# Masking two of five attention units with a GpSimd select, in a post-norm transformer layer

### Which function is being tuned?

```python
x = _layernorm(x + attn(x))
x = _layernorm(x + ffn(x))
# attn
qkv = x @ w_qkv.T
...
q = _rms_norm(q, q_norm_w)
k = _rms_norm(k, k_norm_w)
q, k = _rope(q, k, cos, sin)
attn = jnp.einsum('bhqd,bhkd->bhqk', q, k) * scale
attn = jnp.where(causal, -jnp.inf, attn)
attn = jax.nn.softmax(attn, axis=-1)
out = jnp.einsum('bhqk,bhkd->bhqd', attn, v)
...
# ffn
probs = jax.nn.sigmoid(flat @ router_w.T)
scores, idx = jax.lax.top_k(probs, TOPK)
w = scores / (jnp.sum(scores, axis=-1, keepdims=True) + 1e-06)
```

### Which lines change?

The first and third unit of each group of five get no mask product. Their exponential runs on unmasked scores, and GpSimd then writes zeros into the upper triangle of the diagonal block of the probabilities; the values product waits for that as well. The router's weights are laid out so that one product gives the logits from both halves of the weights, 16 columns for 8, and VectorE adds the halves. For sequences from the third on, the q/k product that falls on the position of the first unit is issued ahead of that unit. The positions of the weight chunks, of the normalised rows, of two scatters and of two subtractions on VectorE are other ones.

```diff
--- before.py
+++ after.py
@@ -87,7 +87,7 @@
 AT = (32, 36)
 PROJ = (34, 38)
 NORMS = (35, 39)
-XN_ROWS = (38, 43)
+XN_ROWS = (40, 43)
 XN_ROWS_LAST = (37, 41)
 XN = (42, 48)
 LG = (52,)
@@ -95,7 +95,7 @@
 RANK = (56,)
 SCATTER = (58, 59, 61, 63)
 SCATTER_2 = (64, 66, 67, 68)
-SPACED = (58, 60, 64, 66)
+SPACED = (58, 63, 65, 66)
 SPACED_2 = (67, 68, 70, 72)
 STORE = (39, 43)
 STORE_XT = (43, 49)
@@ -103,8 +103,9 @@
 LOAD_XIN = (20,)
 LOAD_XT = (-51,)
 UNITS = tuple(range(NPOS))
-CHUNK_AT = 6
-CHUNK_GAP = 18
+SELECTED = (0, 2)
+CHUNK_POS = (10, 30, 50, 70, 90, 110, 130, 144)
+CHUNK_LOW = 2
 LATE_E = 1
 N_FIRST = 4
 EARLY_IN = 153
...
@@ -160,7 +161,7 @@
 
 def chunk_due(g):
 
-    return [k for k in range(len(CHUNKS)) if CHUNK_AT + k * CHUNK_GAP == g]
+    return [k for k in range(len(CHUNKS)) if CHUNK_POS[k] == g]
 
 
 def early_order():
...
@@ -729,6 +730,18 @@
                                      k[:, :, 0:HD].rearrange("p h (s d) -> p h s d", s=2)[:, :, ::-1, :]
                                      ).then_inc(S("nat_ready"), 1)
 
+                def zeroed(c, p):
+
+                    g, u = p // 5, p % 5
+                    pool.wait_ge(S("exp_done"), 20 * c + p + 1)
+                    if u == 4:
+                        part = prob[:, g % 2, :, 1024:1024 + P]
+                    else:
+                        part = prob[:, g % 2, u:u + 2, 0:P]
+                    pool.affine_select(out=part, in_=part, compare_op=ALU.is_ge, fill=0.0, base=0,
+                                       pattern=[[0, 4 if u == 4 else 2], [1, P]], channel_multiplier=-1
+                                       ).then_inc(S("zeroed"), 1)
+
                 def norms(c, u):
 
                     k = 2 * c + u + 1
@@ -787,6 +800,9 @@
                     for c, t in due(QN, g - 1):
                         if c >= 1:
                             nat_high(4 * c + t)
+                    for c, p in due(UNITS, g - 1):
+                        if p % 5 in SELECTED:
+                            zeroed(c, p)
                     for c, t in due(ROPE, g):
                         swap(4 * c + t)
                     for c, u in due(NORMS, g):
...
@@ -1024,7 +1040,7 @@
                                        ).then_inc(S("mc_free"), 1)
                     for c, _ in due(LG, g - 1):
                         act.wait_ge(S("top_ready"), 4 * (c + 1))
-                        act.activation(ex[:], mx[:, :, 0:2], ACT.Exp, scale=-1.0).then_inc(S("ex_ready"), 1)
+                        act.activation(ex[:], mx[:, :, 0:2], ACT.Exp, scale=-1.0 / RS).then_inc(S("ex_ready"), 1)
                     for c, _ in due(SPLIT_X, g):
                         if c >= 1:
                             act.wait_ge(S("xT_loaded"), 16 * (c + 1))
...
@@ -1269,7 +1285,8 @@
                 def chosen(c):
 
                     dve.wait_ge(S("lg_done"), c + 1)
-                    then(dve.tensor_scalar(lg[:].rearrange("p t e -> p (t e)"), mc[:, 0:NT * NE], 1.0 / RS, None, ALU.mult),
+                    then(dve.tensor_reduce(lg[:], mc[:, 0:2 * NT * NE].rearrange("p (t y e) -> p t e y", y=2, e=NE),
+                                           AX.X, ALU.add),
                          "mc_free", NTH["lg", c, 0] + 1)
                     for t in range(NT):
                         dve.max(mx[:, t, :], lg[:, t, :]).then_inc(S("top_ready"), 1)
@@ -1459,12 +1476,12 @@
                         weighed(c)
                     for c, _ in due(RANK, g):
                         ranked(c)
-                    for c, _ in due(SPLIT_X, g - 1):
+                    for c, _ in due(SPLIT_X, g - 3):
                         if c >= 1:
                             dve.wait_ge(S("xT_hi"), c + 1)
                             dve.tensor_tensor(xTh[:, c % 2, 1, :, :], xTf[:, :, :], xTh[:, c % 2, 0, :, :],
                                               ALU.subtract).then_inc(S("xT_lo"), 1)
-                    for k in chunk_due(g - 1):
+                    for k in chunk_due(g - CHUNK_LOW):
                         dve.wait_ge(S("chunk_hi"), k + 1)
                         dve.scalar_tensor_tensor(chunk_hl[:, k % 2, H:2 * H], chunk[k % 2], WS, chunk_hl[:, k % 2, 0:H],
                                                  ALU.mult, ALU.subtract).then_inc(S("chunk_lo"), 1)
@@ -1642,6 +1659,10 @@
                         return [(2 * g + u // 2, 3, 0), (2 * g + u // 2, 1, P)], (2, slice(0, 2 * P))
                     return [(2 * g, 2, 0), (2 * g + 1, 2, 256)], (2, slice(0, 512))
 
+                def ready_unmasked(p):
+
+                    return p % 5 in SELECTED and (p % 2 == 0 or (p - 1) % 5 in SELECTED)
+
                 def scores(b, p):
 
                     par = b % 2
@@ -1652,9 +1673,12 @@
                     for n, (pr, j, col) in enumerate(blocks(p)[0]):
                         for x in range(2):
                             rows = slice(64 * x, 64 * x + 64)
-                            pe.matmul(slot[:, 512 * x + col:512 * x + col + T - P * j],
+                            last = pe.matmul(slot[:, 512 * x + col:512 * x + col + T - P * j],
                                       stk[rows, par, 1, pr, P * j:P * j + P],
-                                      stk[rows, par, 0, pr, P * j:T], start=(n == 0), stop=False, skip_group_check=True)
+                                      stk[rows, par, 0, pr, P * j:T], start=(n == 0),
+                                      stop=p % 5 in SELECTED and n == len(blocks(p)[0]) - 1, skip_group_check=True)
+                            if n == len(blocks(p)[0]) - 1 and x == 1 and ready_unmasked(p):
+                                last.then_inc(S("unit_ready"), 1)
 
                 def masked(p):
 
@@ -1666,12 +1690,13 @@
                         else:
                             out = out.rearrange("p (i q) -> p i q", q=P)
                         last = pe.matmul(out, ident_b[:], mask_b[:, 0:diag[0], :], start=False, stop=True, skip_group_check=True)
-                    last.then_inc(S("unit_ready"), 1)
+                    last.then_inc(S("unit_ready"), 2 if p % 2 == 0 and (p + 1) % 5 in SELECTED else 1)
 
                 def attended(c, g):
 
                     s = 4 * c + g
                     pe.wait_ge(S("exp_done"), 5 * (s + 1))
+                    pe.wait_ge(S("zeroed"), len(SELECTED) * (s + 1))
                     if g == 0:
                         pe.wait_ge(S("ma_free"), NTH["v", c, 1] + 1)
                     if s >= 1:
@@ -1788,6 +1813,11 @@
                         last.then_inc(S("y_done"), 1)
 
                 def step(g):
+                    for c, t in due(QK, g):
+                        if c >= 2 and position(QK, c, t) % NPOS == 0:
+                            pe.wait_ge(S("xT_lo"), c + NT)
+                            pe.wait_ge(S("ma_free"), NTH["qk", c, t])
+                            product(qk_bank(c, t), c, t, slice(0, 2 * D)).then_inc(S("qk_done"), 1)
                     for c, p in due(UNITS, g):
                         if p == 0:
                             pe.wait_ge(S("ma_free"), NTH["tq", c, NT - 1] + 1)
@@ -1796,10 +1826,13 @@
                             for k in (p, p + 1):
                                 scores(c, k)
                             for k in (p, p + 1):
-                                masked(k)
+                                if k % 5 not in SELECTED:
+                                    masked(k)
                     for c, t in due(TR, g):
                         stacked(c, t)
                     for c, t in due(QK, g):
+                        if c >= 2 and position(QK, c, t) % NPOS == 0:
+                            continue
                         if c >= 1:
                             pe.wait_ge(S("xT_lo"), c + NT)
                             if c >= 2 or t >= 2:
@@ -1837,11 +1870,12 @@
                         rows_turned(mc, xnh[:, c % 2], u).then_inc(S("xnT_done"), 1)
                     for c, _ in due(LG, g):
                         pe.wait_ge(S("mc_free"), max(NTH["lg", c, 0], NTH["xn", c, 1] + 1))
-                        four = [(x, y, k) for k in range(DC) for x in range(2) for y in range(2)]
+                        both_halves = [(x, k) for k in range(DC) for x in range(2)]
                         for t in range(NT):
-                            for n, (x, y, k) in enumerate(four):
-                                last = pe.matmul(mc[:, t * NE:(t + 1) * NE], xnT[:, t // 2, x * DC + k, t % 2, :], wrout[:, y, k, :],
-                                                 start=(n == 0), stop=(n == len(four) - 1))
+                            for n, (x, k) in enumerate(both_halves):
+                                last = pe.matmul(mc[:, 2 * t * NE:2 * (t + 1) * NE], xnT[:, t // 2, x * DC + k, t % 2, :],
+                                                 wrout[:, k, :, :].rearrange("p y e -> p (y e)"),
+                                                 start=(n == 0), stop=(n == len(both_halves) - 1))
                         last.then_inc(S("lg_done"), 1)
```

(8 more changed lines are left out.)

### What did one profiled run look like?

How to read it: one execution, slowest core, us unless ns; L and a number is a source line. 1 busy time by engine, 2 the same in 40 slices (tenths; PEclk the granted TensorE clock), 3 DMA queues, 4 the chain that set the end, 5 groups by cost and what they waited for, 6 DMA issues and landing times.

```text
span 941.4 us, 26124 instructions
## 1 busy us (share of the span) xinstructions
PE 882.9 (94%) x9049; PEld 699.4 (74%) x9050; DVE 583.6 (62%) x1206; ACT 613.7 (65%) x1061; POOL 428.9 (46%) x602
## 2 busy tenths in 40 slices
PE   4778999999999979999999999999999999999997
PEld 1444556565556647888888999998999989898886
DVE  8653778988989747783554544444444432437976
ACT  4678988888988867343665555556655454666774
POOL 5342454778868627571234434344434344512311
PEclk8789999999999999999999999999999999999999
DMA  5120231415312256467883122121212111238751
GB/s 178 68 90 1 68 102 52 145 45 158 114 47 100 100 203 217 147 224 275 261 269 111 56 68 68 46 73 51 68 48 76 46 58 48 76 118 284 229 168 56
DMA packets 67601, 108.56 MB, mean 115 GB/s; under 512 B 7648, under 2 KB 45920, under 8 KB 67392
## 3 DMA queue, kind: packets, MB, share of 16 engines
q1 hardware_dynamic: 50144, 73.12, 23.9%
q10 hardware_dynamic: 10896, 16.40, 6.0%
q0 software_dynamic: 6480, 17.97, 5.3%
HBM read 64.48 MB, written 42.98 MB: 114 GB/s over the span
## 4 chain that ended last, share of the span: by engine, by line
PE 63%; POOL 11%; issue 8%; ACT 8%; DVE 6%; DMA 2%; another core or an unknown queue 1%; ACTq 0%; DVEq 0%; POOLq 0%; SPq 0%
PE yb L1916 24%; PE hb L1897 24%; ACT prob L884 4%; PE pv_bank L1681 3%; PE hb L1747 3%; POOL rsum L712 2%; PE tr L1767 1%; POOL xg_rows L753 1%; POOL rsum L709 1%; PE slot L1655 1%; POOL nat L727 1%; POOL vv L736 1%; DMA rs<-resid 1%; PE yb L1784 1%
## 5 line engine op out<-in xcount | busy, mean ns | idle before, releaser
L1056 ACT ACTIVATE hf<-hb,b 128x256 f32<-128x256 f32 (+1 forms) x392 | 154.6, 453 | 197.1 <-PE hb L1897 173.8
L1897 PE MATMUL hb<-xgT,wts 128*128 128x256 f16 (+1 forms) x1872 | 213.3, 263 | 1.9 <-ACT hf L1056 1.6
L1916 PE MATMUL yb<-wts,hh 128*128 x1704 | 210.6, 273 | 0.7 <-DVE hh L1485 0.6
L1485 DVE TENSOR_TENSOR hh<-hf,hh 128x1024 f16<-128x1024 f32 (+1 forms) x98 | 119.0, 1217 | 132.2 <-ACT hh L1061 107.3
L1897 PEld LDWEIGHTS hb<-xgT,wts 128*128 x1872 | 181.2, 98 | 21.3 <-issue 1.6
L819 POOL DMA_INDIRECT y_tok<-yb,dest x71 | 78.2, 1101 | 226.4 <-DVE yb L1497 209.6
L1916 PEld LDWEIGHTS yb<-wts,hh 128*128 128x128 f16 x1704 | 166.3, 98 | 19.7 <-DVE hh L1485 1.0
L884 ACT ACTIVATE prob<-slot 128x1024 f32<-128x1024 f32 x160 | 156.5, 1042 | 36.4 <-PE slot L1668 34.3
L1061 ACT ACTIVATE hh<-hf 128x1024 f16<-128x1024 f32 (+1 forms) x98 | 97.6, 996 | 3.1
L753 POOL DMA_INDIRECT xg_rows<-xnh,sl_i x64 | 74.9, 1170 | 15.4 <-issue 13.1
L1681 PE MATMUL pv_bank<-prob,vst 128*32 128x512 f32 (+3 forms) x1024 | 75.6, 436 | 0.5 <-ACT prob L884 0.5
(11 more groups left out here) (250 smaller groups left out, 1438.4 us busy)
## 6 DMA issues: line engine op xcount, KB each, us to landing
wts<-in_w_all SPq DMA_DIRECT2D x27, 512.0 KB
wts<-y_tok SPq DMA_DIRECT2D x32, 256.0 KB, 4.8
xg<-xg_rows ACTq DMA_DIRECT2D x30, 264.0 KB
xTf<-in_xT SPq DMA_DIRECT2D x8, 512.0 KB
stage<-in_w_all SPq DMA_DIRECT2D x8, 512.0 KB
w_split<-chunk_hl SPq DMA_DIRECT2D x8, 512.0 KB, 3.0
xin<-in_x SPq DMA_DIRECT2D x8, 512.0 KB
resid<-y SPq DMA_DIRECT2D x16, 256.0 KB
```

The costliest lines, as they stand in the source:

```text
L1056: act.activation(hf[:, c, 0:size], hb[c // 2][:, (c % 2) * TT:(c % 2) * TT + size], ACT.Relu, bias=bias, scale=1.0 / WS).then_inc(S("relu_ ...
L1485: dve.tensor_tensor(hh[:, par, 1, cs, 0:size], hf[:, cs, 0:size], hh[:, par, 0, cs, 0:size], ALU.subtract).then_inc(S("h_lo"), 1)
L1897: ins = pe.matmul(hb[hc // 2][:, (hc % 2) * TT:(hc % 2) * TT + size], weights(e, c, w, hc * P, P), xgT[:, par, x * DC + c, 0:size], start= ...
L1916: ins = pe.matmul(bank, hh[:, par, x, hc, P * j:P * j + P], weights(e, DC + hc * D // CH, w, hc * D % CH, D), start=(n == 0), stop=(n == H ...
```

### How long did it take before?

| | before |
|---|---|
| median of 3 runs | 939.65 us (939.44 to 940.9) |
| the profiled execution's own time | 943.1 us |
| its span in the profile | 941.4 us |
| granted TensorE clock, mean | 0.985 |
| TensorE (PE) matmuls busy | 882.9 us, 94% |
| ScalarE (ACT) busy | 613.7 us, 65% |
| VectorE (DVE) busy | 583.6 us, 62% |
| GpSimd (POOL) busy | 428.9 us, 46% |
| mask products (L1668), 320 | 53.4 us of busy time |
| exponentials (L884), 160 of 128x1024 | 156.5 us, 1042 ns each |

### Did it help?

New time over old: 0.9963, so close to no change.

| | before | after |
|---|---|---|
| median | 940.9 us | 937.33 us |
| ratio to before | | 0.9963, 95% interval 0.9952 to 0.9974 |
| the profiled execution's own time | 943.1 us | 935.8 us |
| its span in the profile | 941.4 us | 934.1 us |
| TensorE matmuls busy | 882.9 us | 870.6 us |

The kernel became faster by 0.37%, 3.6 us between the medians, about half of the 6.5 us that were forecast. The medians are over 17 executions each, and the ratio leaves out two outliers, one of the kernel after in the slow state (952.9 us at a granted clock of 0.94, where 1.00 is 2.4 GHz) and one of the kernel before (1505.2 us). The two profiled executions differ by more than the medians do, 7.3 us, so the profiles serve to place gains and losses, and the medians to size them.

The account below looks back on a forecast made before the run. The prediction took TensorE's issue time to bound the attention stage; 1.9 us saved in each of six steady sequences would give 11 us, of which it took a bit over half, 6.5 us, for 933.0 us, range 927 to 941.

Parts of the forecast that it names:

- the even spread of the chunks: Weight chunk splits on VectorE in the attention stage: only spread evenly, with no gain counted for it.
- TensorE's issue time sets the pace: Attention stage, steady stretch: TensorE, busy 39.2 of 41 us per sequence, has little idle time and sets the pace.
- its 1.9 us each: TensorE savings per attention sequence from masks, logits and the earlier q/k product; six steady sequences would give 11 us.
- VectorE gains nothing to do: VectorE in the attention stage, busy 37.3 of 41 us: no added work, chunk splits only spread evenly.
- The values product should seldom wait: TensorE's values product comes two or more positions after GpSimd's select, so it should seldom wait for it.
- The rival of the forecast: In-order GpSimd: selects waiting for exponentials delay swaps and duplication, 0.6 us each; some 957 us; chance of slower 0.15.
- the single terms on TensorE: Per attention sequence: masks 0.9 us, logits 0.4 us, and the moved q/k product filling a 0.64 us wait.
- The masks of a pair: Four mask products on TensorE take 0.34 us; dropping two short ones saves about 0.11 us, 0.9 us a sequence.
- the logits: 32 logit products on TensorE, 0.87 us, become 16 of double width, about 0.44 us: 0.4 us saved.
- the 0.64 us wait of a sequence's first scores: TensorE's scores wait for ScalarE's stack copy; the q/k product moved ahead can fill these 0.64 us.
- The select: Eight GpSimd selects of 128x256 per sequence, estimated at 0.4 to 0.8 us each, 3 to 6.5 us per sequence.

### Why the forecast gain came only by half

Measured were 937.33 us against 940.9 before, ratio 0.9963; forecast were 933.0 us, 6.5 us under the 939.65 us measured then, in a range of 927 to 941, and faster. "Three steady sequences" are the fourth to the sixth of the eight; in them TensorE's granted clock (1.00 is its upper level, 2.4 GHz) was 0.99 to 1.00 but for the one kernel noted.

**The direction was right, but not through what the forecast built on, and so in part by luck.** The main cause of the outcome: the GpSimd selects cost the kernel 8.9 us (the kernel after takes 937.3 us, and 928.4 us with the selects left out and those units unmasked), while the mask products that they replace are worth 4.45 us (932.85 us with all masks on TensorE again). The select is a net loss of 4.5 us; put alone on the kernel before, it made that slower by 3.5 us (944.4 against 940.9). The gain of the whole comes from the rest of the change, which without the select brings 8.1 us (932.85 against 940.9). In three steady sequences that rest brings only 1.7 us (120.2 against 121.9). One part of it was measured, with the selects in the kernel: with the weight chunks at their old positions the kernel after takes 940.9 us, 3.6 us more. The forecast gave the even spread of the chunks nothing. The shares of the merged logits, the q/k product issued earlier, and the other positions were not separated.

**The step that failed: "TensorE's issue time sets the pace".** The forecast read TensorE's 39.2 busy of 41 us as a bound. In the steady sequences it is none: with the masks off TensorE and no select in their place, it worked 3.0 us less in three sequences, and these took 120.5 us against 120.2 with the masks. The six steady sequences in which the forecast placed its 1.9 us each became 1.4 us longer instead (a third of 126.1 less 121.9, from the three in the table). What goes with the length of three steady sequences is VectorE's busy time, for 280 instructions (278 in the kernel before with the select alone, whose clock was 0.97 there):

| kernel | VectorE busy | TensorE busy | GpSimd busy | three sequences |
|---|---|---|---|---|
| all masks on TensorE, rest of the change | 109.4 us | 115.6 us | 97.5 us | 120.2 us |
| two of five units unmasked, no select | 109.7 us | 112.5 us | 97.4 us | 120.5 us |
| before | 110.1 us | 115.8 us | 93.4 us | 121.9 us |
| after, chunks at old positions | 113.0 us | 114.4 us | 104.6 us | 125.0 us |
| before with the select alone | 114.6 us | 116.0 us | 102.9 us | 126.1 us |
| after | 115.4 us | 113.3 us | 105.2 us | 126.1 us |
| selects on another tile, no one waits | 115.5 us | 113.7 us | 105.4 us | 126.2 us |
| after, three scatters later | 108.3 us | 112.4 us | 104.1 us | 121.5 us |

In the first seven the length less VectorE's time is 10.7 to 12.0 us, whatever TensorE does. In the last one it is 13.3 us, as TensorE then waits 7.3 us for GpSimd's copies. GpSimd's whole load does not set the length: with 104.1 us of it the last kernel is 4.5 us shorter than the kernel after.

That VectorE is the engine that binds is read from this table and is not shown; no run made VectorE faster by itself. One more row speaks for it: the waits of VectorE that the profile lists are 5.6 us in the kernel after and 5.6 us with all masks on TensorE, so the 5.9 us between them lie in its instructions and not in its waits. Against VectorE alone speaks the chain of releases that the profile follows back. Over these sequences of the kernel after it runs mostly over GpSimd (POOL), the scatters with 17.5% and the selects with 10.0%, though GpSimd itself waits 13.9 us there for VectorE. The waits of VectorE and of GpSimd in the kernel after, and the chain:

```profile
DVE y L1249 <- PE mb L1864: 3.0, 3, 1.0
DVE rsum L1197 <- POOL rsum L713: 2.6, 3, 0.9
POOL vv L749 <- DVE vv L1268: 10.9, 3, 3.6
POOL nat L728 <- DVE nat L1222: 3.0, 3, 1.0
by line: issue 25.9%; POOL xg_rows L766 17.5%; POOL prob L741 10.0%; POOL rsum L713 7.6%; POOL nat L721 7.0%; POOL rsum L710 6.6%; POOL vv L749 6.1%; POOL nat L728 6.0%; POOL y L794 4.7%; POOL nat L729 4.3%; POOL vv L753 1.8%; POOL xnh L762
```

Whether VectorE or the two of them in turn set the pace stays open; that TensorE does not is shown.

**The step "VectorE gains nothing to do" failed with it.** It gained no instruction, and 5.3 us per three sequences over before, 6.0 us over the kernel with all masks back, which is 0.25 us on average for each of 24 selects. This is no fixed price: with the selects kept and three of GpSimd's row scatters moved behind them, VectorE took 108.3 us, and the kernel 935.1 us (ratio 0.9924, against 0.9963 for the kernel after).

**"The values product should seldom wait" was wrong, and it did not matter.** It waited 1.7 us once a sequence, as its select stood behind three scatters of 1.0 to 1.5 us in GpSimd's program. But with the selects working on another tile and no one waiting for them, the kernel took 938.3 us, no less than the kernel after and 9.9 us more than with no select at all (928.4 us). The waits before TensorE's transposes for GpSimd's copies grew instead, from 1.5 to 5.3 us in three sequences. The rival of the forecast, that a select waiting for its exponential holds up the swaps and copies behind it, had the right engine and not the right reason: in three steady sequences the 24 selects waited 0.1 us in all, which leaves the time that GpSimd's instructions take ahead of the copies. Its 957 us was far too much.

**The sizes of the single terms on TensorE were about right.** The masks of a pair fell from 0.34 to 0.23 us and the logits from 0.87 to 0.47 us, and of the 0.64 us wait of a sequence's first scores 0.19 us was left. The select took 580 ns in an estimated 0.4 to 0.8 us. The sum failed because these savings were credited to an engine that was not the limit in the stretch where the forecast placed its six steady sequences.

**Where the gain did come.** From the first values product to that of the fourth sequence the kernel after needs 119.4 us against 126.2, and for the last stretch 58.8 against 60.1, the last stretch with the clock at 0.97 after and 1.00 before. There VectorE has room (87.7 busy of 119.4 us), and savings of TensorE seem to pass through: without masks and selects the first stretch is 118.4 us, with the masks 121.5. With the select alone on the kernel before it stays at 126.2 us. But the granted clock of the first stretch was 0.97 before and with the masks back, and 0.99 after and without masks and selects. An estimate from these figures: 3% of 121.5 us less 1% of 118.4 us is 2.5 us, so up to 2.5 of the 3.1 us that the masks seem to be worth there can be clock and not work. The 4.45 us between the two medians stand on four executions of each kernel, at clocks of 0.984 to 0.987 and 0.986 to 0.988.

### What carries over to other kernels?

In a pipeline where four engines are each busy for more than three quarters of a period, the busiest one need not be the one that sets it: ask which engine's instructions get longer when work is moved beside them, and test it by leaving the work out altogether. Work moved to GpSimd can lengthen VectorE's instructions beside it and hold up what stands behind it in GpSimd's program; count it in both places, and try it at other places of the program, as three moved scatters gave back 4.5 us in three sequences here. A wait that appears in the profile after a change is not yet its cost: make the wait go without the work, and see whether the time goes too.

### What did the runs show of the hardware?

The same VectorE instructions over three steady sequences, first of the kernel after and then of the one with all masks on TensorE (count, busy us, mean ns):

```profile
L1222 DVE TENSOR_TENSOR nat<-qn,nat 128x512 f16<-128x512 f32 x12 | 13.4, 1120 | 0.3
L1189 DVE TENSOR_REDUCE ssq<-sq 128x32 f32<-128x512 f32 x12 | 8.1, 676 | 0.0
L1231 DVE TENSOR_TENSOR an<-mb,rcp 128x256 f32<-128x256 f32 x12 | 5.1, 424 | 0.4
...
L1299 DVE TENSOR_TENSOR oh<-iota_e,ix 128x64 f32<-128x64 f32 x3 | 2.5, 822 | 0.1
```
```profile
L1222 DVE TENSOR_TENSOR nat<-qn,nat 128x512 f16<-128x512 f32 x12 | 10.0, 836 | 0.3
L1189 DVE TENSOR_REDUCE ssq<-sq 128x32 f32<-128x512 f32 x12 | 8.1, 676 | 0.0
...
L1299 DVE TENSOR_TENSOR oh<-iota_e,ix 128x64 f32<-128x64 f32 x3 | 1.0, 323 | 0.1
```

The subtraction that reads two tiles of SBUF grew from 836 to 1120 ns, and the small comparison of two SBUF tiles from 323 to 822 ns. The reduction, which reads one, stayed at 676 ns to the nanosecond, and the product of a PSUM bank with one SBUF tile was 424 ns before the change and after it. So of these four it is those with two SBUF inputs that changed. Not all such instructions grew: the subtraction of a weight chunk, which also reads two tiles of SBUF, took 1802 ns with all masks on TensorE and 1211 ns in the kernel after. The 6.0 us are what is left over when instructions meet others of GpSimd than before. One place where the subtraction grew in the kernel after, on GpSimd and then on VectorE, and last the same two subtractions with all masks on TensorE:

```profile
223.22 0.62 POOL L721 CAST nat<-qn 128x512 f16<-128x512 f32 x1
223.79 0.91 POOL L741 TENSOR_SCALAR_AFFINE_SELECT prob<-prob 128x256 f32<-128x256 f32 x1
```
```profile
223.11 2.82 DVE L1222 TENSOR_TENSOR nat<-qn,nat 128x512 f16<-128x512 f32 x2
```
```profile
224.18 2.01 DVE L1222 TENSOR_TENSOR nat<-qn,nat 128x512 f16<-128x512 f32 x2
```

Two subtractions take 2.82 us while GpSimd casts and selects; in the kernel with the masks back the same two take 2.01 us, beside a cast and no select. The Trainium skill, in "SBUF — State Buffer", section "Who interferes with whom", states that a VectorE instruction with two SBUF inputs contends with a GpSimd instruction that reads SBUF, and that one with at most one SBUF input, outside the 2-port performance modes, does not. The rows above agree on both counts: 836 to 1120 ns for the one kind, 676 and 676 ns for the other. A cast with one SBUF input did vary between the kernels (the cast of the attention output, 454 ns before, 571 ns after, 427 ns with three scatters later); what it met there is open.
